# Waiting for scatters in fours, and gathering in pairs over three attention items, on GpSimd

**Profile.** The page is one execution under the profiler, slowest core; times in us unless marked ns, Lnnn a source line. Parts: engine busy times, 40 slices in busy tenths (PEclk is TensorE's granted clock), DMA queues, the critical chain, the costliest instruction groups (busy, mean ns, idle before and its releaser), DMA issues.

```text
span 1261.0 us, 19014 instructions
## 1 busy us (share of the span) xinstructions
PE 1191.1 (94%) x6756; PEld 752.2 (60%) x6756; DVE 867.9 (69%) x1617; ACT 770.1 (61%) x1413; POOL 380.3 (30%) x462
## 2 busy tenths in 40 slices
PE   4999999999389999999999999989999999999997
PEld 4888889999345555554555555545555554455542
DVE  6733233232589887888888888878888887878870
ACT  4544455555106766676676767656776765676676
POOL 0077400000574340327334031724303082530000
PEclk9799999999659999999999999989999999999999
DMA  8011335554121010121101012110101211010100
GB/s 309 10 50 51 97 108 169 170 159 127 47 52 42 3 35 8 28 50 37 32 4 33 4 35 49 37 33 4 32 4 35 49 33 36 4 33 3 35 3 5
DMA packets 69998, 64.85 MB, mean 51 GB/s; under 512 B 23952, under 2 KB 57616, under 8 KB 69392
## 3 DMA queue, kind: packets, MB, share of 16 engines
q1 hardware_dynamic: 65808, 55.24, 16.6%
q0 software_dynamic: 4096, 8.40, 2.3%
HBM read 30.06 MB, written 18.35 MB: 38 GB/s over the span
## 4 chain that ended last, share of the span: by engine, by line
PE 66%; DVE 6%; issue 1%; DMA 1%; SPq 0%; ACT 0%; POOLq 0%; POOL 0%; DVEq 0%
PE pa L1132 22%; PE pa L1144 20%; PE pa L1155 18%; DVE neg_half L1286 4%; PE pa L1189 3%; PE pa L1179 2%; PE pa L1184 1%; DVE acc L1342 1%; DVE expd L867 0%; DVE v_raw L868 0%; PE pa L1172 0%; DMA q_mask<-q_raw 0%; DVE pre L1315 0%; DMA w_all<-in_wqkv 0%; SPq L980 0%
## 5 line engine op out<-in xcount | busy, mean ns | idle before, releaser
L1286 DVE TENSOR_REDUCE neg_half<-pa 128x1 f32<-128x512 f32 x1024 | 646.9, 684 | 137.8 <-PE pa L1155 128.3
L1217 ACT ACTIVATE prob<-pa 128x512 f32<-128x512 f32 x1024 | 550.3, 598 | 242.0 <-PE pa L1132 232.4
L1132 PE MATMUL pa<-q_raw,k_mask 128*128 128x512 f32 x1024 | 436.4, 431 | 7.9 <-issue 7.6
L1155 PE MATMUL pa<-k_raw,q_mask 128*128 128x512 f32 x1024 | 416.1, 414 | 10.3 <-DVE neg_half L1286 7.7
L1132 PEld LDWEIGHTS pa<-q_raw,k_mask 128*128 128x128 f32 x1024 | 192.7, 189 | 245.3 <-ACT prob L1217 168.7
L1144 PE MATMUL pa<-prob,v_st 128*32 128x512 f32 x2048 | 274.8, 609 | 0.9 <-ACT prob L1217 0.7
L1155 PEld LDWEIGHTS pa<-k_raw,q_mask 128*128 128x128 f32 x1024 | 198.5, 194 | 59.5 <-DVE neg_half L1286 26.6
L1069 POOL TENSOR_TENSOR result<-attn,acc 128x128 f32<-128x128 f32 x32 | 14.7, 460 | 434.8 <-DVE attn L1328 434.5
L575 ACT ACTIVATE hidden<-ps,w 128x512 f32<-128x512 f32 x92 | 63.3, 688 | 69.9 <-PE ps L486 67.9
L503 PEld LDWEIGHTS ps<-w,hidden 128*128 128x128 f32 x736 | 94.4, 191 | 6.2
L503 PE MATMUL ps<-w,hidden 128*128 128x128 f32 x736 | 96.6, 275 | 0.0
(11 more groups left out here) (164 smaller groups left out, 1083.0 us busy)
## 6 DMA issues: line engine op xcount, KB each, us to landing
k_mask<-k_raw SPq DMA_DIRECT2D x64, 128.0 KB, 2.4
w<-in_w SPq DMA_DIRECT2D x23, 322.0 KB, 4.0
q_mask<-q_raw SPq DMA_DIRECT2D x64, 96.0 KB
slots<-zero SPq DMA_DIRECT2D x4, 1472.0 KB, 12.1
w_raw<-in_w SPq DMA_DIRECT2D x23, 256.0 KB, 3.1
x_tok<-slots SPq DMA_DIRECT2D x23, 256.0 KB, 3.6
answers<-y_tok SPq DMA_DIRECT2D x23, 256.0 KB, 2.3
x_q<-in_x SPq DMA_DIRECT2D x4, 512.0 KB, 6.0
```

The costliest lines, as they stand in the source:

```text
L1132: nc.tensor.matmul(score_bank(n, par, s)[:, :], k_mask[par][:, j, kt * P:(kt + 1) * P], q_raw[par][:, qh * CH:(qh + 1) * CH], start=True, ...
L1155: nc.tensor.matmul(m_ps[(k + par) % MB][:, :], q_mask[par][:, j, qt * P:(qt + 1) * P], k_raw[par][:, kh * CH:(kh + 1) * CH], start=True, s ...
L1217: nc.scalar.activation(prob[s // J % 2][:, j, :], score_bank(n, par, s)[:, :], ACT.Exp, scale=SCALE)\
L1286: nc.vector.tensor_reduce(out=neg_half[par][:, qt, j, kh:kh + 1], in_=m_ps[(k + par) % MB][:, :], axis=AX.X, op=ALU.max, negate=True)\
```

**Old kernel.**

| | us |
|---|---|
| median of 3 runs | 1263.94 (1262.71 to 1264.79) |
| the profiled execution's own time | 1262.99 |
| span of its trace | 1261.0 |
| PE (TensorE matmul) busy | 1191.1 (94%) |
| DVE (VectorE) busy | 867.9 (69%) |
| ACT (ScalarE) busy | 770.1 (61%) |
| POOL (GpSimd) busy | 380.3 (30%) |

**Reference program.**

```python
def reference(x, ...):                      # x: 4 x 1024 x 128
    xn = _layernorm(x)
    s = _L0_attn_ref(xn, w_qkv, b_qkv, w_lepe, b_lepe)
    g = _silu(_L0_ffn_ref(xn, ...))
    return x + s * g

def _L0_ffn_ref(u, ...):
    h_s = _experts_mlp(u, g_shared, W1_s, b1_s, W2_s, b2_s).sum(axis=-2)
    scores = sigmoid(u @ centroids)
    gpk, i_topk = top_k(scores, 2)
    gk = gpk / scores.sum(axis=-1, keepdims=True)
    routed_topk = take_along_axis(_experts_mlp(u, g_routed, W1_r, ...), i_topk)
    return u + h_s + (gk[..., None] * routed_topk).sum(axis=-2)
```

**Patch.** In the expert stage GpSimd now waits after the scatters of every second tile, so that four at a time are on their way. In the attention the gather waits after every second one. The gather of batch 0 stays whole, at n = -1; that of a later batch is cut in three parts of 6, 4 and 6 gathers, which are done at the same place of the second, third and fourth item of the batch before, and no longer all 16 in the fourth.

```diff
                     nc.gpsimd.indirect_dma_start(out=io["slots"], ...)\
                       .then_inc(moved_in, 16)
+                if t % 2 == 1:
+                    pool.wait_ge(moved_in, 16 * TOPK * (t + 1))
             pool.wait_ge(moved_in, 16 * TOPK * TILES)
...
-            def gather(b):
+            def gather(b, first, last):
 
                 if b > 0:
                     pool.wait_ge(added, KT * TOPK * b)
-                for k in range(TOPK):
-                    for t in range(KT):
-                        nc.gpsimd.indirect_dma_start(out=picked[k][:, t, :], ...)\
-                          .then_inc(picked_in, 16)
+                for i in range(first, last):
+                    k, t = i // KT, i % KT
+                    nc.gpsimd.indirect_dma_start(out=picked[k][:, t, :], ...)\
+                      .then_inc(picked_in, 16)
+                    if i % 2 == 1:
+                        pool.wait_ge(picked_in, 16 * (KT * TOPK * b + i + 1))
+
+            def gathers(n):
+
+                if n == -1:
+                    gather(0, 0, KT * TOPK)
+                elif n > 0 and n % HG > 0 and n // HG + 1 < B:
+                    cuts = (0, 6, 10, KT * TOPK)
+                    gather(n // HG + 1, cuts[n % HG - 1], cuts[n % HG])
...
                     silu(batch_of(n))
-                if batch_of(n + 1) is not None:
-                    gather(batch_of(n + 1))
+                gathers(n)
                 if a:
                     combine(n, par, 0, base)
```

More of the change, by code:

```diff
@@ L1032, in values @@
                                       v_raw[par][:, :, :, :].rearrange("p t j d -> p (t j) d")).then_inc(v_st_ok, 1)
-            def gather(b):
+            def gather(b, first, last):
                 if b > 0:
                     pool.wait_ge(added, KT * TOPK * b)
-                for k in range(TOPK):
-                    for t in range(KT):
-                        nc.gpsimd.indirect_dma_start(out=picked[k][:, t, :], out_offset=None, in_=io["answers"],
-                                                     in_offset=bass.IndirectOffsetOnAxis(
-                                                         ap=keep["slot"][:, k, b * KT + t:b * KT + t + 1], axis=0))\
-                          .then_inc(picked_in, 16)
+                for i in range(first, last):
+                    k, t = i // KT, i % KT
+                    nc.gpsimd.indirect_dma_start(out=picked[k][:, t, :], out_offset=None, in_=io["answers"],
+                                                 in_offset=bass.IndirectOffsetOnAxis(
+                                                     ap=keep["slot"][:, k, b * KT + t:b * KT + t + 1], axis=0))\
+                      .then_inc(picked_in, 16)
[7 more added lines that the diff above has]
+                    gather(n // HG + 1, cuts[n % HG - 1], cuts[n % HG])
             def silu(b):
```

**Effect.** The kernel now needs 0.75% more time.

The changed kernel takes 1272.13 us (median of 10 runs, 1269.46 to 1275.33) against 1262.47 us for the kernel before in the same comparison: a ratio of 1.0075, 95% interval 1.0063 to 1.0087, or 9.7 us slower. Forecast was 1275 us, between 1264 and 1287. The span of the profiled execution is 1270.4 us (before: 1261.0), TensorE is still busy for 94% of it.

What follows compares the result with a forecast made beforehand. TensorE, 94% busy, was taken to bound the kernel. Scatters +15 us, gather of batch 0 +6 and later batches -10 sum to +11; forecast 1275 us, range 1264 to 1287.

Steps and rivals of the forecast that it cites:

- +15 us for the scatters: Expert stage: fifteen new waits move the x_tok load about 18 us, 12 reach the path, plus 2 to 4: +15 us.
- +6 for the first gather: Gather of batch 0: eight pair waits at 1.2 us put it 9 to 10 us later, some 2.7 slack: +6 us.
- -10 for the later batches: Later batches: gathers in parts of six end before TensorE's 2.52 us stall point, so it goes, three times: -10 us.
- All three waits: TensorE's waits the change acts through: first x_tok behind scatters, first gather, stall from later batches' 16 gathers.
- the clock and the late weights: First routed unit: second-layer weights load behind x_tok, and the clock drops after the stall: 2 to 4 us more.
- The strongest way to the other side: Whole kernel: waits cost 0.4 us, scatters within slack, first gather costs little, three stalls go: 1256 us; faster 0.12.

**Why the prediction was right, and which terms were off.**

The forecast was 1275 us with a range of 1264 to 1287, built from three terms: +15 us for the scatters, +6 for the first gather, -10 for the later batches. The kernel takes 1272.13 us, 9.7 us (0.75%) more than the 1262.47 us of the kernel before. The main cause is the wait for the landing of every four scatters: alone, it makes the kernel 12.7 us slower, and in its trace TensorE stands 11.3 us for the first sorted tokens. The pair waits in the gather of batch 0 add some 9 us, and the spreading of the later gathers gives back some 12. All three waits acted as forecast; one part of the first term, the clock and the late weights, failed. That the sum came so close, +11 forecast and +9.7 measured, is in part luck: the terms were off by 2 to 4 us each, and not all the same way. Below, "the front" is the work that prepares an item, and the start of GpSimd's share of it shows how far the changed kernel lies behind; what that grows by is called a step.

1. *Four scatters that are waited for take about 1.2 us more, fifteen waits some 18 us, of which 6 are slack.* Right in kind, with the slack a little too small. From the first scatter to the last it is 18.7 us longer, 1.25 us a wait: the next scatter starts 2.49 us behind the last one's start (74.12 to 76.61, for instance) instead of 1.27. By the Trainium skill, "Perfetto Trace Analysis", section "DMA Instruction — SWDGE (GPSIMD)", the end of such an instruction in a profile is the end of writing descriptors, not of the transfer; the trace agrees, with 0.96 us for the instruction and another 1.53 us idle until the wait is over. TensorE stands 11.4 us for the first sorted tokens, against 12 forecast. Their load goes out 20.4 us later (167.54 instead of 147.15) and their transpose 13.2, so 7.2 us were slack: the forecast took 3.6 us for the landing, the median of 23 loads, and this one took 2.8 to 2.9 in the changed kernel. That slack decides was shown by waiting behind every sixteen scatters: counted from the first scatter, the load goes out 4.0 us later, the transpose doesn't move, and TensorE never waits for it.

2. *Another 2 to 4 us for the lower clock behind the stall and for second-layer weights that come late.* This step failed; the estimate rested on no row. The first transpose of sorted tokens is 13.2 us late, and so is the first front of the attention on GpSimd (364.89 against 351.68): nothing was added. The clock did fall, to 0.50 while TensorE stood and 0.78 in the 8 us behind, and the first four transposes took 1.11 us instead of 0.60. But before the change TensorE waited 1.51 us for VectorE's low parts (x_lo) just there. The first matmul of the first routed unit, before and after:

```profile
160.22 0.48 PE L484 MATMUL ps<-x_hi,w_hi 128*128 128x512 f32 x1 [1.51 <-DVE x_lo L696]
...
173.26 0.61 PE L486 MATMUL ps<-x_hi,w_hi 128*128 128x512 f32 x1
```

It starts 13.0 us late, and no wait stands in front of it: the slower work went into a wait that had been there already.

3. *Eight pair waits of 1.2 us put the first gather 9 to 10 us later, 2.7 are slack: +6.* Right in kind, too small. The step at item 0 is 9.6 us; with the pair waits but no spreading and no scatter waits it is 8.9. The mis-sized part is the landing, taken from the scatters as 2.24 us from the start of the last one. In the chain a gather takes 2.48 to 3.08 us, and 0.26 more until the next starts, so that a pair takes 4.0 us. From the first gather's start to the last's it is 29.6 us (406.51 - 376.90) and was 18.9: 10.7 us for seven waits, 1.53 each, as the eighth comes behind the last gather and can't delay it. That gather then lands after 3.08 us, 0.84 more than was taken. Both together, less the slack of 2.7, make the 8.8 us by which VectorE's first addition moves beyond the 13.2 that were there already (409.61 against 387.56). VectorE waits 7.92 us and TensorE, behind it, 6.08; the clock is 0.76 and 0.67 in the 12 us from 406, and the step is some 0.7 us more than the 8.8. Kernels whose gather of batch 0 has no new wait also moved by 0.1 to 1.6 us here, so the term is known to about 1.5 us.

4. *The stall at the start of a batch's first item goes, three times 3.3 us.* Right in its mechanism, and more than forecast: -4.2, -5.3 and -4.1 us. The forecast's own two parts, 2.52 us of standing and 1.3 of lower clock, make 3.8 us and three times that 11.5; the -10 left 1.5 out without a reason. The trace before doesn't name what released TensorE there (it calls 2.52 us "issue"); that SyncE's order was the cause was read from its queue and then shown twice. In the queue of the kernel before the store goes out only once the combine is done, and the shift rows right behind it, though ScalarE had finished them at 590.4:

```profile
594.91 0.38 SPq L1006 DMA_DIRECT2D out<-result  x1
595.40 2.59 SPq L1000 DMA_DIRECT2D q_raw<-shift_t  x4
```

With the shift rows issued ahead of the store and GpSimd left alone, the kernel takes 1250.26 us instead of 1262.5. With the gathers made longer but left together, the stall grows from 2.52 to 14.91 us and the kernel takes 1310.39 us. Of the 5.3 us, 1.3 aren't the change's: two kernels that leave the gathers alone also came out 1.3 us earlier at that point than the profiled execution before.

5. *The strongest way to the other side was a wait of only 0.4 us, with the scatters inside their slack: 1256 us.* It didn't come about; a wait measured 1.25 us. With no waits at all the spread kernel takes 1250.28 us.

The parts add up: 12.7 us for the scatter waits alone, -12.2 for the spreading alone, and 8.9 for the first gather (9.6 when it is read from the changed kernel itself) make 9.4 to 10.1; measured were 9.7.

Not settled: the first scatter starts 1.7 us later in the profile of the changed kernel, 2.0 and 0.7 in those of the two kernels that only add scatter waits, and 0.3 to 0.4 earlier in the three others. Of this 1.2 us arise at the end of the prologue. In the three kernels with new scatter waits TensorE's last sixteen matmuls of the prologue take 3.42 us, at a granted clock of 0.50 from 40 to 44 us; in the other four kernels they take 1.9 to 2.2 us at 0.64 to 0.76. VectorE's first work of the expert stage starts 4.28 us behind its last of the prologue instead of 3.07. The new waits come later than all of this, each kernel has one profile, and why the clock differs is open. So the scatter waits cost between 11.5 us (what is added behind the first scatter) and 12.7 us (the whole time).

**What to carry to other kernels.**

A wait for a landing in a queue of indirect transfers costs the landing less what the issue would have taken anyway; multiply it by the waits, and subtract the slack at the next consumer before calling it a cost. A queue that is worked through in order ties unrelated transfers together: look for a store that waits for a slow engine in front of a copy that a fast one needs, and try swapping them before moving the slow engine's work. When a stall is labelled with no releaser, follow what the engine needs next to the queue that issues it.

**What the runs showed of the hardware.**

An indirect transfer of 64 KB (128x128 f32) issued by GpSimd occupies it for 0.95 us and can be followed by the next after 0.30, but a wait for it ends about 2.5 us behind its start for a scatter and mostly 2.5 to 2.9 us for a gather (4.1 at most in the changed kernel). The Trainium skill, "DMA: Bandwidth & Descriptors", section "Anatomy of one DMA — SWDGE (gpsimd) path", gives about 2.0 us plus the bytes over 436 GB/s, which would be 2.15 us for 64 KB (an estimate from that page). The scatters' median landing of 2.2 us agrees with it; the gathers of the changed kernel land after 2.6 us in the median (2.4 to 3.8), so for them the measured number is the one to use.

TensorE's granted clock was 1.00 up to the wait for the first sorted tokens, 0.50 from 164 to 170 us, in which it did nothing, 0.78 from 170 to 178, in which it worked again, and 1.00 from 178 to 186. In the stall of 14.91 us (pair waits without the spreading) it was 0.50 too. A stall of 2.5 us in the kernel before still cost clock (0.78 in 600 to 606).
